# Memory stage with the maps ahead of the differences, rotary tables on GpSimd, and the scans in two parts

## The chip, the cores and the metric

The kernel runs on the eight cores of one Trainium2 chip. Each core works on its own half of one of four sequences, with no exchange between them. The metric is the device time in microseconds of the slowest core. A core has five engines with queues of their own: TensorE (PE, with its weight loads as PEld), VectorE (DVE), ScalarE (ACT), GpSimd (POOL) and SyncE (SP), which here only issues transfers. An engine works through its queue in the order of the program and meets the others at semaphores.

## What is computed

The reference is a mixer layer, then two layers of local attention with a gated feed-forward. Only the mixer is touched. Cut to what matters (`x` is layer-normalised; T = 1024 tokens a core, 256 channels, K = 4 decays, H = 2 heads, 2 slots of 128 cells):

```python
xn = rms_norm(x)
u = silu(causal_conv4(xn, conv_w)) * sigmoid(xn @ gate_w.T + gate_b)
inp = (u @ state_in_w.T).reshape(B, T, K, d)
s[t] = sigmoid(state_decay_logit) * s[t-1] + inp[t]          # per k and channel
long = s.reshape(B, T, K * d) @ state_out_w.T
ridx, widx = route(u @ read_bits_w.T), route(u @ write_bits_w.T)
for t in range(T):      # keys and values in cells, blended by the write gate
    keys, vals = mem_k[ridx[t]], mem_v[ridx[t]]
    read[t] = softmax(keys @ q[t] * scale) @ vals
    mem[widx[t], next_slot] += g[t] * (new[t] - mem[widx[t], next_slot])
y = x + gate_long * long + gate_mem * (read @ mem_out_w.T)
out = y + silu(rms_norm(y) @ mlp_up_w.T + b) @ mlp_down_w.T + b2
```

## The kernel before

**Stages.** `build_mixer` is the first block, `build_ffn` the second; between them all engines meet. In the mixer the tokens lie in 8 windows of 128. Only the last six are wanted at the output; they form two groups, windows 2 to 4 (`first`) and 5 to 7 (`second`).

**The front.** VectorE normalises each window into `XN` (L801), TensorE transposes it (`transposed`, L333), ScalarE copies it to `XNT` (L550). TensorE makes the gate products (L354) and VectorE the convolution (L816). ScalarE applies sigmoid to the gates and Silu to the convolution, VectorE multiplies both into `UT` (L828). The first constants (`ident`, `conv_w`, `cols`, `rowsv`, `flags`, `powsel`) share one semaphore, `s_c`, and TensorE, ScalarE, VectorE and GpSimd wait for all six.

**The state space.** Since the state is linear, the scan runs over `UT` itself: eight scans (4 decays by 2 halves of the channels, L776) on VectorE write `SS`, each over all 1024 tokens. The two projections become eight small maps, `Comb`: TensorE multiplies `state_in` by `state_out` (`state_maps`, L425), ScalarE evacuates (`maps`). `long(w)` then sums eight products of `SS` and `Comb` for one window (L435, written as 16 matmul instructions in the trace), and ScalarE scales it into `XN`.

**The memory.** Bits of the route come from `bit_sums` (L363), gates of retention from `keep_sums` (L370). `rows_written` spreads the cell numbers over all partitions, ScalarE copies them (L582), VectorE takes the parity of each write (`write_parity`, L841 to L843). `slots` on TensorE adds the parity into the cells; `cell_values` (L848 to L855) makes the values to be written and raises `kvm_done`. ScalarE's `cell_differences` (L600) and `read_differences` (L608) compare cells, VectorE's `chain` (L862, L864, with the identity repeated eight times, `IdT`), `last_weights`, `new_weights` and `old_weights` turn that into weights. Then window by window a `state_step` on TensorE (L447) and VectorE (L891 to L896) carries the memory on, `read_new` and `read_old` read it for one group, `gathered`, `scores` and `values` make the softmax, `memory_out` (L482 to L489) the product with `mem_out`, and `y_complete`, `squares`, `y_mean_squares`, GpSimd's `y_scale` (L729) and `y_normalised` (L950) the normalised `y`. Last come `ynT` and the first group's up-projection, `mlp_up` (L345). `State` lies in the buffer of `UT`.

**What sets the order.** It is written out by hand, engine by engine. Evacuations of TensorE's results by ScalarE go through a ring of two banks, `a_ps`, and those by VectorE through another, `d_ps`, so both engines follow one list of units, `mixer_units`. ScalarE does the maps in three parts around the two `cell_differences`; TensorE does them in three parts around the two `slots`. Before the second `long`s neither engine does `ynT`. On VectorE the last eight scans are done before the chain, and its last four instructions make the rotary tables for the attention (L993).

## Time and profile before

| | us |
|---|---|
| median of 3 runs (all runs 431.76 to 444.09) | 432.78 |
| profiled execution, its own time | 432.54 |
| its span on the slowest core (all cores 427.3 to 430.8) | 430.8 |
| TensorE busy in the span | 351.8 (82%) |
| VectorE busy | 285.4 (66%) |
| ScalarE busy | 213.0 (49%) |
| GpSimd busy | 111.8 (26%) |

The mixer fills the first 142.5 us or so of the span, a third of it; the shares above are means over both blocks. A timeline row gives the start in us, the duration, the engine and line, the operation, what it writes and reads, how many instructions are merged (their duration is then that from the first start to the last end) and in brackets the idle time of the engine before them and what ended it. The row of a stage gives busy time and number of instructions of each engine, then the granted clock of TensorE as a share of 2.4 GHz (0.50 is 1.2 GHz), the share of the DMA engines and GB/s.

### The profile page before, as it was taken

What the parts mean: (1) busy time and instruction counts of PE and PEld (TensorE: products, weight loads), DVE (VectorE), ACT (ScalarE), POOL (GpSimd) and SP (SyncE); (2) the same over time, 40 slices, a digit from 0 to 9 for tenths busy, and PEclk for the clock granted to TensorE, in tenths of its full rate; (3) what the DMA queues carried; (4) which work ended last, traced back from release to release, by engine and by line L of the source; (5) the groups of instructions that cost most, each with busy time, mean ns of one, the idle gap of its engine ahead of it and who ended that gap; (6) DMA issues with size and microseconds to landing.
All of it is one profiled execution on the core that took longest, in us unless ns stands there. A gap on an engine that the chain in (4) does not pass through costs nothing.

```text
span 430.8 us, 6344 instructions; the slowest of 8 cores (427.3 to 430.8 us)
## 1 busy us (share of the span) xinstructions
PE 351.8 (82%) x2236; PEld 276.5 (64%) x2236; DVE 285.4 (66%) x652; ACT 213.0 (49%) x522; POOL 111.8 (26%) x96
## 2 busy tenths in 40 slices
PE   0888459958679899987988877999887898879987
PEld 0425337855546567865877666979765677758785
DVE  5769999374226624489999765474589996554734
ACT  1475381210323424156886648445347786784441
POOL 3100000000045103565556001213366534012220
PEclk9999856968966999989999989999999999999999
DMA  7920005600000510030008040000000000000000
GB/s 151 253 67 2 1 0 156 189 0 1 2 0 0 116 66 0 2 114 1 2 2 277 12 118 11 7 0 2 2 1 2 1 2 8 6 9 12 14 27 24
DMA packets 14319, 17.85 MB, mean 41 GB/s; under 512 B 1474, under 2 KB 12716, under 8 KB 14288
## 3 DMA queue, kind: packets, MB, share of 16 engines
q1 hardware_dynamic: 14288, 17.45, 14.5%
q8 instruction: 18, 0.29, 0.3%
q14 instruction: 13, 0.11, 0.1%
HBM read 16.13 MB, written 0.66 MB: 39 GB/s over the span
## 4 chain that ended last, share of the span: by engine, by line
PE 27%; DVE 21%; issue 11%; ACT 6%; POOL 1%; DVEq 0%; ACTq 0%; POOLq 0%
PE d_ps L1413 5%; PE qk_ps L1389 4%; DVE SM L1782 4%; PE d_ps L1532 3%; PE a_ps L1420 2%; DVE HT L1860 2%; PE d_ps L1503 2%; PE o_ps L1481 2%; PE a_ps L1389 2%; PE a_ps L1398 2%; ACT SM L1581 2%; PE d_ps L1398 2%; PE d_ps L1456 1%; DVE QKr L1770 1%; DVE OT L1789 1%
## 5 line engine op out<-in xcount | busy, mean ns | idle before, releaser
L1652 POOL TENSOR_TENSOR Rn<-Ssum,Half 128x16 f32<-128x16 f32 (+1 forms) x11 | 30.7, 2794 | 71.1 <-DVE Ssum L1759 71.1
L1581 ACT ACTIVATE SM<-SM,Nb 128x256 f32<-128x256 f32 (+1 forms) x80 | 38.8, 488 | 16.2 <-DVE Nb L1782 16.1
L1389 PE MATMUL qk_ps<-Wqkv,XT 128*128 128x512 f32 x126 | 33.8, 419 | 6.0 <-DVE XT L1747 4.7
L1389 PEld LDWEIGHTS qk_ps<-Wqkv,XT 128*128 128x128 f32 x126 | 24.2, 197 | 12.6 <-issue 7.0
L729 POOL TENSOR_TENSOR m_Rd<-m_Rd,Half 128x3 f32<-128x3 f32 x2 | 1.7, 856 | 116.3 <-DVE m_Rd L782 116.3
L1782 DVE CUSTOM_DVE_ANT_0 SM<-d_ps,Mk 128x256 f32<-128x256 f32 (+1 forms) x80 | 28.0, 406 | 3.3 <-PE d_ps L1456 3.3
L1456 PE MATMUL d_ps<-KT,QT 64*128 64x128 f32 x304 | 22.3, 284 | 8.5 <-ACT KT L1547 5.5
L1662 POOL TENSOR_TENSOR Rd<-Ve,Half 128x1 f32<-128x1 f32 x10 | 5.5, 553 | 88.9 <-DVE Ve L1842 88.9
L1456 PEld LDWEIGHTS d_ps<-KT,QT 64*128 64x128 f32 x304 | 18.8, 187 | 13.9 <-issue 9.1
L1532 PE MATMUL d_ps<-W,HTlate 128*128 128x256 f32 (+1 forms) x120 | 24.8, 301 | 1.3 <-DVE HTlow L1715 1.2
L1481 PE MATMUL o_ps<-PT,V 128*64 128x128 f32 x304 | 21.4, 282 | 5.4 <-ACT PT L1547 5.4
L435 PE MATMUL m_a_ps<-m_Comb,SS 128*128 128x256 f32 x96 | 25.4, 433 | 0.5 <-issue 0.5
L1547 ACT ACTIVATE PT<-a_ps 128x512 f32<-128x512 f32 (+1 forms) x40 | 21.0, 572 | 9.7 <-PE a_ps L1468 9.6
L1656 POOL TENSOR_TENSOR QKr<-QKr,Stage 128x1024 f32<-128x1024 f32 (+1 forms) x11 | 25.1, 2279 | 0.0
L435 PEld LDWEIGHTS m_a_ps<-m_Comb,SS 128*128 128x128 f32 x96 | 21.0, 221 | 5.2 <-issue 1.5
L1398 PE MATMUL a_ps<-ZT,W 128*128 128x384 f32 (+3 forms) x144 | 22.4, 311 | 2.2 <-issue 2.2
L1398 PE MATMUL d_ps<-ZT,W 128*128 128x384 f32 (+3 forms) x144 | 23.7, 314 | 0.4 <-DVEq L1863 0.2
L1398 PEld LDWEIGHTS a_ps<-ZT,W 128*128 128x128 f32 (+1 forms) x144 | 20.3, 176 | 3.4 <-issue 2.6
L1566 ACT ACTIVATE Sq<-qk_ps 128x1024 f32<-128x1024 f32 (+1 forms) x11 | 10.9, 988 | 23.4 <-PE qk_ps L1389 23.4
L1398 PEld LDWEIGHTS d_ps<-ZT,W 128*128 128x128 f32 (+1 forms) x144 | 20.4, 176 | 3.0 <-DVEq L1863 1.9
L1481 PEld LDWEIGHTS o_ps<-PT,V 128*64 128x64 f32 x304 | 16.8, 139 | 8.7 <-issue 8.0
L1503 PE MATMUL d_ps<-Wo,OT 128*128 128x256 f32 x120 | 17.8, 301 | 5.3 <-DVE Nb L1782 5.3
(219 smaller groups left out, 856.2 us busy)
## 6 DMA issues: line engine op xcount, KB each, us to landing
Stage<-wqkv SPq DMA_DIRECT2D x2, 1536.0 KB, 9.2
W1Stage<-w SPq DMA_DIRECT2D x2, 1364.0 KB, 10.4
Stage<-w SPq DMA_DIRECT2D x2, 640.0 KB
m_X<-x SPq DMA_DIRECT2D x8, 128.0 KB, 3.8
MixerMlp<-state_in SPq DMA_DIRECT2D x1, 1024.0 KB, 10.9
MixerMlp<-state_out_t SPq DMA_DIRECT2D x1, 1024.0 KB, 13.4
MixerMlp<-up_wt SPq DMA_DIRECT2D x1, 1024.0 KB, 7.9
MixerMlp<-down_wt SPq DMA_DIRECT2D x1, 1024.0 KB, 10.2
```

The lines of the kernel that those rows point to most:

```text
L435: last = nc.tensor.matmul(bank[:, 0:D], SS[:, k, c, w * P:(w + 1) * P], Comb[:, k, c, :], start=(i == 0), stop=(i == K * NC - 1))
L1389: last = nc.tensor.matmul(bank, lhs[x][c], Wqkv[y][:, c, part * INNER:(part + 1) * INNER], start=(c == 0 and (x, y) == HIGH_LOW[0]), stop= ...
L1398: last = nc.tensor.matmul(bank[0:n, 0:tokens], W1[y][:, c, first:first + n], ZT[x][:, c, 0:tokens], start=(c == 0 and (x, y) == HIGH_LOW[0 ...
L1413: last = nc.tensor.matmul(bank[v, 0:D], sh.MixHid[g][:, m, t0:t0 + v.stop - v.start], sh.DownT[:, m, :], start=(m == 0), stop=(m == NU - 1))
L1456: mm = nc.tensor.matmul(banks[r][:, (2 * i + blk) * P:(2 * i + blk + 1) * P], QT[half, 2 * a + i, :], KT[half, two(w - 1 + blk), 2 * a + i ...
L1481: last = nc.tensor.matmul(o_ps[r * DH:(r + 1) * DH, pair * P:(pair + 1) * P], V[:, (w - 1 + blk) % 4, head * DH:(head + 1) * DH], PT[:, 2 ...
L1503: last = nc.tensor.matmul(bank[:, 0:D], OT[x][:, i, :], Wo[y][:, i, :], start=(i == 0 and (x, y) == HIGH_LOW[0]), stop=(i == NHP - 1 and ( ...
L1532: last = nc.tensor.matmul(bank[:, 0:D], HTparts[x][0:n, m, t0:t0 + P], W2[y][0:n, m, :], start=(m == 0 and (x, y) == HIGH_LOW[0]), stop=(m ...
L1581: last = nc.scalar.activation(s, s, ACT.Exp, bias=Nb[:, two(w), 2 * u + i:2 * u + i + 1], scale=-1.0, accum_out=Rs[:, two(w), head:head + 1])
L1652: nc.gpsimd.tensor_tensor(Rn[:, heads(w)], Ssum[:, heads(w)], Half[:, heads(w)], ALU.pow).then_inc(rn_done, 1)
L1656: nc.gpsimd.tensor_tensor(q, q, T2.rearrange("p a h d -> p (a h) d")[:, heads(w), :], ALU.add).then_inc(qkr_sum, 1)
L1782: last = nc.vector.tensor_tensor_reduce(SM[:, two(w), u, i, k, :], bank[:, i, k, :], mask[:, k, :], -QK_SCALE, -MASKED * 100, ALU.add, ALU ...
```

## The change

- `ident` raises a semaphore of its own, `s_id`; the other five constants keep `s_c`. TensorE waits for `s_id` alone. ScalarE does the eight `xnT` evacuations first, then waits for `s_c`.
- ScalarE takes the gates of both token groups before the Silus, not one before and one after. `IdT` is made after the maps.
- Maps: TensorE does three, `slots(0)`, three, `slots(1)`, two (before two, two, four). ScalarE evacuates all eight before `cell_differences`.
- The scans are cut at token 640, the end of the first group. The eight first parts stand where the scans stood. The eight second parts go on from the last column of the first and stand between VectorE's steps of the two reads: three behind `values(0)`, two behind `y_complete(0)`, one behind `y_mean_squares(0)`, two behind `scores(1)`.
- `long` of the second group waits for all sixteen; it goes behind `ynT` of the first group and two units of `mlp_up`, on TensorE and ScalarE. On VectorE `y_complete(0)`, `y_mean_squares(0)` and `y_normalised(0)` come ahead of `gathered(1)`.
- `State` has a buffer of its own.
- The rotary tables are made on GpSimd, behind `kvm_done`, not at VectorE's end.

```diff
-MAPS_FIRST, MAPS_BETWEEN, MAPS_LAST = range(0, 2), range(2, 4), range(4, K * NC)
+MAPS_FIRST, MAPS_BETWEEN, MAPS_LAST = range(0, 3), range(3, 6), range(6, K * NC)
+
+
+SCANNED = [slice(0, (MLP_GROUPS[0][-1] + 1) * P), slice((MLP_GROUPS[0][-1] + 1) * P, T)]
...
-    order += [("A", "long", w) for w in MLP_GROUPS[1]]
     order += [("A", "ynT", w) for w in MLP_GROUPS[0]]
     order += [("A", "up", 0, m) for m in range(UPS_FIRST)]
+    order += [("A", "long", w) for w in MLP_GROUPS[1]]
...
-        State = UT[:].rearrange("p c t -> p (c t)").rearrange("p (w a d) -> p w a d", w=NH, d=2 * KD)
+        State = sb("State", [P, NH, CELLS, 2 * KD])
...
-                for dst, src in ((Id[:], ident), (ConvW[:], conv_w), (Cols[:], cols), (Rv[:], rowsv), (sh.Flags[:], flags),
+                sp.dma_start(Id[:], ident).then_inc(s_id, 16)
+                for dst, src in ((ConvW[:], conv_w), (Cols[:], cols), (Rv[:], rowsv), (sh.Flags[:], flags),
...
-                    pe.wait_ge(ss_done, K * NC)
+                    pe.wait_ge(ss_done, K * NC * (1 + group_of(w)))
...
-                pe.wait_ge(s_c, 6 * 16)
+                pe.wait_ge(s_id, 16)
...
-                for w in second:
-                    long(w)
                 for w in first:
                     transposed("ynT", w, XN, yn_done, w - F + 1)
                 mlp_up(range(UPS_FIRST))
+                for w in second:
+                    long(w)
...
-                act.wait_ge(s_c, 6 * 16)
                 act.wait_ge(s_set, 1)
+                for w in range(NH):
+                    transposed("xnT", w, XNT, PAD + w * P)
+                act.wait_ge(s_c, 5 * 16)
                 nc.scalar.activation(Dec[:], DecL, ACT.Sigmoid).then_inc(dec_done, 1)
                 nc.scalar.activation(NegB[:], GateB[:, 0:1], ACT.Copy, scale=-1.0)
-                nc.scalar.activation(IdT[:], bcast(Id[:], 0, NH), ACT.Copy)
                 nc.scalar.activation(SelH[:], Sel[:], ACT.Copy).then_inc(sel_done, 1)
-                for w in range(NH):
-                    transposed("xnT", w, XNT, PAD + w * P)
-                gates(0)
+                for g in range(NG):
+                    gates(g)
                 warm(ACT.Silu)
...
                 warm(ACT.Sigmoid)
-                gates(1)
...
                 maps(MAPS_FIRST)
-                cell_differences(0)
                 maps(MAPS_BETWEEN)
-                cell_differences(1)
+                maps(MAPS_LAST)
+                act.wait_ge(s_id, 16)
+                nc.scalar.activation(IdT[:], bcast(Id[:], 0, NH), ACT.Copy)
+                for h in range(H):
+                    cell_differences(h)
                 for h in range(H):
                     read_differences(h)
...
-                maps(MAPS_LAST)
...
                 read_pieces(0)
+                warm(ACT.Exp)
                 read_weights(0)
                 read_pieces(1)
                 reads_transposed(0)
+                squares(0)
+                for w in first:
+                    transposed("ynT", w, YNT, (w - F) * P)
+                read_weights(1)
+                warm(ACT.Silu)
+                mlp_hidden(range(UPS_FIRST))
                 for w in second:
                     long(w)
-                read_weights(1)
-                squares(0)
-                warm(ACT.Silu)
-                for w in first:
-                    transposed("ynT", w, YNT, (w - F) * P)
-                mlp_hidden(range(UPS_FIRST))
                 reads_transposed(1)
...
+                pool.wait_ge(s_tab, 3 * 16)
+                pool.wait_ge(kvm_done, H * ASSOC)
+                for layer in range(DEPTH):
+                    for swap, tab in enumerate((sh.Cs, sh.Ss)):
+                        nc.gpsimd.tensor_tensor(sh.Tab[layer][swap][:], tab[:], bcast(sh.Qs[:, layer, swap], 0, NW + 1), ALU.mult)
...
-                def scans(which):
+                def scans(which, group=0):
+
+                    toks = SCANNED[group]
+                    n = toks.stop - toks.start
+                    if group:
+                        dve.wait_ge(ss_done, K * NC)
                     for i in which:
                         k, c = divmod(i, NC)
-                        nc.vector.tensor_tensor_scan(SS[:, k, c, :], bcast1(Dec[:, k:k + 1], T), UT[:, c, :], 0.0,
+                        before = SS[:, k, c, toks.start - 1:toks.start] if group else 0.0
+                        nc.vector.tensor_tensor_scan(SS[:, k, c, toks], bcast1(Dec[:, k:k + 1], n), UT[:, c, toks], before,
                                                      ALU.mult, ALU.add).then_inc(ss_done, 1)
...
                 values(0)
+                scans(range(0, 3), 1)
+                y_complete(0)
+                scans(range(3, 5), 1)
+                y_mean_squares(0)
+                scans(range(5, 6), 1)
+                y_normalised(0)
                 gathered(1)
                 scores(1)
-                y_complete(0)
+                scans(range(6, K * NC), 1)
                 values(1)
-                y_mean_squares(0)
-                y_normalised(0)
                 y_complete(1)
                 y_mean_squares(1)
                 y_normalised(1)
-                dve.wait_ge(s_tab, 3 * 16)
-                for layer in range(DEPTH):
-                    for swap, tab in enumerate((sh.Cs, sh.Ss)):
-                        nc.vector.tensor_tensor(sh.Tab[layer][swap][:], tab[:], bcast(sh.Qs[:, layer, swap], 0, NW + 1), ALU.mult)
```

## Rows read from the trace of the kernel before

**Rows 1.** Stages: stretch, length, busy PE, PEld, DVE, ACT, POOL, clock, DMA share, GB/s.
```profile
48.00:54.00 6.00, 0.09 (x1) 0.12 (x1) 5.57 (x11) 2.67 (x11) 0.00 (x0) 0.81 0.00 1
54.00:62.00 8.00, 3.67 (x8) 2.41 (x8) 8.00 (x6) 8.00 (x27) 0.00 (x0) 0.50 0.00 0
...
97.00:102.40 5.40, 4.14 (x16) 1.83 (x13) 4.26 (x10) 0.48 (x1) 0.00 (x0) 1.00 0.00 0
102.40:115.00 12.60, 12.26 (x49) 10.13 (x48) 0.42 (x1) 1.25 (x3) 0.00 (x0) 0.86 0.01 2
```

**Rows 2.** Timeline of VectorE.
```profile
9.30 2.83 DVE L801 TENSOR_SCALAR m_XN<-m_X,m_Mv,m_Rr 128x256 f32<-128x256 f32 x8
...
29.35 1.50 DVE L828 TENSOR_TENSOR m_UT<-m_UT,Stage 128x512 f32<-128x512 f32 x2 [2.61 <-ACTq L567]
...
39.61 0.46 DVE L841 TENSOR_SCALAR RowsHalf<-RowsHalf,m_Rv 128x1024 f16<-128x1024 f16 x1
...
54.96 6.65 DVE L776 TENSOR_TENSOR_SCAN SS<-m_Dec,m_UT 128x1024 f32<-128x1024 f32 x3
...
80.68 0.42 DVE L891 COPY m_UT<-m_d_ps 128x256 f32<-128x256 f32 x1 [5.82 <-PE m_d_ps L447]
...
95.33 0.83 DVE L938 TENSOR_REDUCE m_Rdv<-m_XNT 128x96 f32<-128x384 f32 x1
...
115.31 0.17 DVE L929 TENSOR_REDUCE m_Sm<-m_At 128x3 f32<-128x12 f32 x1 [12.36 <-ACT m_At L625]
...
140.68 1.48 DVE L993 TENSOR_TENSOR Ss<-Ss,Qs 128x768 f32<-128x768 f32 x1
```

**Rows 3.** Timeline of ScalarE.
```profile
12.41 0.63 ACT L550 ACTIVATE m_XNT<-m_a_ps 128x256 f32<-128x256 f32 x2
...
24.78 2.19 ACT L653 ACTIVATE m_UT<-m_HC 128x512 f32<-128x512 f32 x4
...
36.15 1.08 ACT L582 ACTIVATE RowsHalf<-m_rd_ps 128x512 f16<-128x512 f32 x2
...
51.33 2.17 ACT L600 ACTIVATE m_DC<-m_rd_ps,m_Col 128x127 f16<-128x127 f32 x8 [6.19 <-DVE m_Col L848]
...
141.85 0.66 ACT L550 ACTIVATE PT<-m_a_ps 128x256 f32<-128x256 f32 x2 [0.31 <-PE m_a_ps L333]
```

**Rows 4.** Timeline of TensorE.
```profile
10.76 1.11 PE L333 MATMUL m_a_ps<-Id,m_XN 128*128 128x128 f32 x4 [10.76 <-DMA m_Sel<-powsel]
...
16.59 9.27 PE L354 MATMUL m_a_ps<-m_XNT,m_GateT 128*128 128x512 f32 x16
...
31.17 1.91 PE L363 MATMUL m_d_ps<-m_UT,m_Wcat 128*36 128x512 f32 x4
...
42.75 1.97 PE L425 MATMUL m_a_ps<-MixerMlp 128*128 128x256 f32 x8
...
67.12 13.08 PE L435 MATMUL m_a_ps<-m_Comb,SS 128*128 128x256 f32 x48 [0.52 <-issue]
...
126.31 0.72 PE L482 MATMUL m_a_ps<-Id,m_Rdv 128*32 128x128 f32 x3
...
132.36 8.36 PE L345 MATMUL m_a_ps<-PT,MixerMlp 128*128 128x288 f32 x24
```

**Rows 5.** Instructions of single lines, with their durations in ns (least, median, most).
```profile
L993 DVE TENSOR_TENSOR Cos<-Cs,Qs x1: 945/945/945, 137.0 to 137.0; 128x768 f32<-128x768 f32 x1
L993 DVE TENSOR_TENSOR Sin<-Ss,Qs x1: 1484/1484/1484, 137.9 to 137.9; 128x768 f32<-128x768 f32 x1
...
L1793 DVE TENSOR_TENSOR Wo<-Stage,Wo x2: 2922/2922/2922, 206.8 to 332.5; 128x1024 fp32r<-128x1024 f32 x2
...
L1659 POOL TENSOR_TENSOR QKr<-QKr,Rn x11: 1042/1966/2073, 171.4 to 358.9; 128x1024 f32<-128x1024 f32 x10, 128x512 f32<-128x512 f32 x1
...
L950 DVE TENSOR_SCALAR m_XN<-m_XA,m_Rd x6: 804/811/881, 118.7 to 136.3; 128x256 f32<-128x256 f32 x6
```

**Rows 6.** Groups by line, 0 to 143 us: busy us, mean ns, idle before.
```profile
L557 ACT ACT_TABLE_LOAD x4 | 5.1, 1283 | 0.2
```

More of the change, by code:

```diff
@@ L263, in build_mixer @@
         old_ps = rd_ps[:, H:2 * H, 0:n * 2 * KD].rearrange("p h (a d) -> p h a d", d=2 * KD)
-        s_c, s_g, s_w0, s_w = sem("const"), sem("gate_weights"), sem("state_maps"), sem("weights")
+        s_id, s_c, s_g, s_w0, s_w = sem("identity"), sem("const"), sem("gate_weights"), sem("state_maps"), sem("weights")
         s_tab, staged = sem("tables"), sem("staged")
@@ L620, in read_weights @@
                 def read_weights(g):
-                    if g == 0:
-                        warm(ACT.Exp)
                     act.wait_ge(sc_done, g + 1)
@@ L723, in _ @@
                 nc.gpsimd.tensor_tensor(Rd[:], Ve[:, 0, :], Half[:, 0:NH], ALU.pow).then_inc(rd_done, 1)
-                pool.wait_ge(s_c, 6 * 16)
+                pool.wait_ge(s_c, 5 * 16)
+                pool.wait_ge(s_tab, 3 * 16)
[3 more added lines that the diff above has]
+                        nc.gpsimd.tensor_tensor(sh.Tab[layer][swap][:], tab[:], bcast(sh.Qs[:, layer, swap], 0, NW + 1), ALU.mult)
                 def y_scale(g):
@@ L802, in _ @@
                                             ALU.subtract, ALU.mult).then_inc(xn_done, 1)
-                dve.wait_ge(s_c, 6 * 16)
+                dve.wait_ge(s_c, 5 * 16)
                 dve.wait_ge(s_set, 1)
```

## The prediction

> **What bounds the kernel now.** Read the table of stages first. From 48 to 62 us VectorE is busy 5.57 of 6.00 and 8.00 of 8.00 us while TensorE does almost nothing at a granted clock that falls to 0.50; from 102.4 to 115 it is the other way round: TensorE 12.26 of 12.60 us, VectorE 0.42 [rows 1]. So the memory stage is a relay, and what counts is which engine holds the baton. The timelines by engine tell that. VectorE goes almost without a pause from 29.35 to 74.86 us, then waits 5.82 us for TensorE before its first state step at 80.68 [rows 2]: TensorE was in the first `long`, 67.12 to 80.20 [rows 4]. VectorE waits a second time, 12.36 us before 115.31, for ScalarE's `At` [rows 2], because ScalarE evacuates the second `long` first. Up to 29 us the front sets the pace: TensorE starts at 10.76 behind the last of six constants [rows 4]. At the end ScalarE stops at 142.51 (141.85 + 0.66) and VectorE's tables at 142.16 (140.68 + 1.48) [rows 2, 3], so the tables alone end nothing.
>
> **The sum** is made against the profiled execution, 432.54 us (span 430.8 and 1.7 around it); the median of the runs is 432.78, 0.24 above. Times below are of that trace, before, unless "now" is said for the changed kernel.
>
> **The front.** `ident` gets its own semaphore; SP's order of transfers is the same. TensorE now waits for XN(0), 9.30 + 0.41 = 9.7 us [rows 2], not 10.76. ScalarE evacuated the first transpose at 12.41 behind `Dec`, `NegB`, `IdT` and `SelH` [rows 3]; now at about 10.4. All eight follow at the old pace, so the gate matmuls move from 16.59 to about 14.7 and end near 24.0 instead of 25.86 (16.59 + 9.27) [rows 4]. `Dec`, `NegB` and `SelH` fall into ScalarE's wait for the first gate.
>
> But ScalarE now takes all four gates ahead of Silu. The last evacuation ends at about 24.7; a table load of 1.28 [rows 6] and the warm-up make 26.3; four Silus take 2.19 [rows 3], with the products (1.50 for two [rows 2]) behind them: the first half of UT is ready at about 28.2, the second at 29.6 (before: 29.35 + 1.50 = 30.85). `bit_sums(0)`, `keep_sums(0)` and `bit_sums(1)` run one after the other, four matmuls each, 1.91 in the row, 1.72 without the tail: 5.2 together. At full clock they end at 28.2 + 5.2 = 33.4, no earlier than before (31.17 + 1.91 = 33.08 [rows 4]). TensorE has then idled some 4.2 us. In the one long idle stretch of the trace the granted clock fell: 0.81 on the mean from 48 to 54, 0.50 after that [rows 1]. So I expect these sums to start at 1.2 GHz. Bounds: 0, if 2.4 GHz holds, and 5.2, if all of them run at half rate; I take 2.5, as the first `long` also came back from half rate while it ran: its 48 matmuls took 13.08 against 12.26 for the second, which itself began low. `bit_sums(1)` now ends at 35.9.
>
> From there to the last copy of the written rows it was 4.15 (36.15 + 1.08 - 33.08) [rows 3]; now 40.05. `write_parity` waits for that copy: 40.05 against 39.61 [rows 2]. Two shortened scans ahead of it gain nothing, since ScalarE's copy comes last there.
>
> **The middle.** A scan of 1024 tokens is 2.2 (6.65 for three) [rows 2]; 640 of them, with 0.08 fixed, 1.45. From 39.61 to 54.96 there were 15.35 us with two such scans in them, now 13.8: 53.8. But `slots(1)` now lies behind six maps instead of four. Maps began 5.5 us after the last copy (42.75 against 37.23) [rows 3, 4], now at 45.6; six at 0.985 (1.97 for two [rows 4]) and two `slots` of some 0.8 make 53.1, then `cell_values(1)` needs 2.0: 55.1. That is even with 54.96. The last three scans shrink from 6.65 to 4.3: 59.4 against 61.6. ScalarE copies all maps by 55.5; `IdT` (one of four instructions between 10.76 and 12.41 [rows 3, 4], so under 1.7) and the differences of one head (2.17 [rows 3]) end by 59.4, just in time for the chain.
>
> **The tables on GpSimd** are queued behind `kvm_done`, that is at 55.1, when VectorE starts those scans; nothing waits behind them on GpSimd until `y_scale`, 40 us later. Nearest rows: 128x512 took 1.04, 128x1024 1.97 [rows 5], so 128x768 about 1.5. What they cost VectorE is the main unknown, since no scan ran beside GpSimd here. Beside GpSimd's sums the later table products took 1.48 instead of 0.945, 0.54 lost each, and `Wo` 2.92 for 128x1024, where 0.945 x 1024/768 = 1.26 was due: 1.66 lost to one GpSimd instruction [rows 5]. Bounds for four instructions: 0.6 (the scans run freely beside them and only the last one meets the chain) and 4 x 1.66 = 6.6. A scan reads two operands of SBUF as these products do, and stands nearest to `Wo`, which met a long instruction: I take 1.45 each, 5.8, half on the scans and half on the chain.
>
> The page "SBUF — State Buffer" of the Trainium skill (section "SBUF: two separate sides") says that a GpSimd instruction and a VectorE one with two SBUF inputs share a port pair that one of them locks for its whole length. By that each table would cost its full 1.5, 6.0 in all, and the end would be 431.0; by the 0.54 of the later products alone, 2.2 in all, the sum gives 427.2. The trace agrees with the lock in `Wo`'s 1.66, and no run here shows it for a scan.
>
> So the scans end at 59.4 + 2.9 = 62.3; chain and weights take the old 13.25 (61.6 to 74.86) and another 2.9: 78.45. TensorE's first `long` starts at 62.3 and takes 13.1: 75.4, hidden. The first state step moves from 80.68 to 78.45: **2.2 gained**; TensorE's stall is gone and VectorE is late instead. On SP the three loads behind the last map and the `Stage` load behind the old-read weights are released earlier or as early; none ended a wait in this stretch. A `State` of its own costs no instruction.
>
> **The tail**, in old times (subtract 2.2). Values(0) ends at 96.16 (95.33 + 0.83) [rows 2]. On VectorE come three scans of 384 tokens (0.9 each: 98.8), y_complete(0), which waits for TensorE until about 102.2, two scans (104.0), the mean and one scan (105.0), y_normalised(0) at 0.81 each [rows 5] (107.5), gathered(1) and scores(1), most of the 4.26 busy between 97 and 102.4 [rows 1], with 0.7 for GpSimd's residual sums beside them (111.9), and two scans (113.7). ScalarE does Exp, a table load of 1.28 [rows 6] and the first hidden unit: 114.4. Only then can the second `long` start, 12 us later than the 102.4 of before [rows 1]; TensorE does `ynT` and two `up` units in the gap. It takes 12.3 to 13.1, to 127.2, and memory_out(1), at 126.31 before [rows 4], follows: 0.9 late. It finds a high clock, worth some 0.4. The rest, 8.36 of `up` [rows 4] and the transposes, stays. So **0.5 lost**: VectorE's 12.36 us wait goes, but the path still holds the same `long`, now behind VectorE's line. Taking 5.15 of tables off VectorE's end gives 0, since ScalarE ends at 142.51 anyway; were ScalarE quicker, they would have counted.
>
> 432.54 - 2.2 + 0.5 = **430.8 us**.
>
> **Rivals.**
> Tables beside the scans (0.28): they cost 0.6. Then VectorE is ready at 59.4 + 13.25 + 0.6 = 73.3 and TensorE's `long` ends at 72.5: 7.4 gained, less 0.5, 425.6; with the clock kept high in the sums 2.5 less, 423.1. For it: VectorE's broadcast `Dec` is one column, a small read. Against it: the 1.66 of `Wo`.
> The clock holds (0.10): sums at 2.4 GHz, tables in turns, 428.3. Against it: 0.50 after the idle stretch at 48 [rows 1].
> Nothing reaches the end (0.12): TensorE, waiting for VectorE's weights after its `long`, falls to 1.2 GHz and does the first reads at half rate; that can eat the 2.2 whole: 433.0. For it: the 3 us that it would wait, 75.4 to 78.45. Against it: the state steps keep it at work in between.
> Slower (0.05): the low clock of the sums lasts until `slots(1)`. TensorE's work from `bit_sums(0)` to there is at full rate at least 5.2 for the three sums, 1.7 for `keep_sums(1)`, 5.9 for six maps and 1.6 for the slots, 14.4; half rate adds as much, of which 2.5 are counted: 430.8 + 11.9 = 442.7. It decides if 0.50 still stands when the projections begin (about 39 us): `cell_values(1)` waits for `slots(1)` already, so each further microsecond counts. For it: the clock stayed at 0.50 from 54 to 62 although TensorE worked 3.67 us there [rows 1].
>
> **The numbers.** The forecast has 0.45, with 427.2 to 434 of its own (tables 2.2 to 6.6, clock 0 to 5.2, both seldom at one end). The first rival's high-clock third (0.09) and the quicker half of the rest (0.10) lie under 423.9, that is faster by over 2%, about what a measurement of this kernel can tell from no change: 0.19. Slower by over 2% (441.2): the 0.05, and 0.02 for a low clock and long tables together. Within 2%: 0.74. The range for 8 in 10, from the lower half of the first rival to a stacked low clock: 423 to 436.
>
> **What would show it.** ScalarE's Silus at about 26 us, `bit_sums(0)` near 28 and a clock of 0.50 around 30; `write_parity` near 40; `slots(1)` behind six maps, VectorE waiting for it; scans of 1.45 that read 2.5 to 3 where the tables run, and tables of 1.5 to 3; the first `long` done before VectorE's weights; the second at about 112 us of the new trace; VectorE idle at the stage's end, and the stage ending near 141. Wrong it would be if scans and tables overlap without growing, or if the sums run at full rate.

## The result, and the profile after

The changed kernel took 441.5 us (median of 4; 438.75 to 442.77) beside 438.09 us for the kernel before (median of 4; 431.76 to 444.09). The ratio is 1.0225, interval 1.0168 to 1.0282, which is neither clearly slower nor the same. The forecast was 430.8 with a range of 423 to 436, so the number lies outside. That ratio can't be understood without one thing: in every execution of the changed kernel there, at least one pair of neighbouring cores had its granted TensorE clock cut to 0.81 for long stretches of the feed-forward and attention, while the kernel before was compared by executions that, by their times (431.76 to 432.78), had none. The kernel was therefore timed twice more, on other chips, as two of the experiments: 0.9966 (0.9936 to 0.9996), and, where hardly any execution had a cut, 433.21 against 432.78, 1.0006 (0.9997 to 1.0015). By itself the change makes no difference that matters.

The first comparison's profile of the changed kernel shows both kinds of core side by side. The view of its cores:

```profile
core 4: 430.6 us, clock 0.944
...
core 6: 436.6 us, clock 0.886
```

The table of stages for core 6 and then for core 4 (stretch, length, busy PE, PEld, DVE, ACT, POOL, clock, DMA share, GB/s):

```profile
138.00:146.00 8.00, 7.89 (x36) 5.51 (x37) 4.95 (x8) 2.76 (x1) 0.19 (x1) 1.00 0.68 178
147.00:205.00 58.00, 53.74 (x234) 40.96 (x232) 30.11 (x74) 22.37 (x49) 22.62 (x13) 0.81 0.08 24
209.00:306.00 97.00, 90.15 (x676) 78.74 (x675) 63.55 (x166) 57.97 (x143) 24.46 (x18) 0.81 0.16 48
307.00:436.00 129.00, 111.01 (x874) 94.34 (x873) 86.26 (x227) 74.99 (x194) 42.23 (x29) 0.99 0.03 9
```
```profile
150.00:200.00 50.00, 44.94 (x219) 34.35 (x217) 28.21 (x72) 20.30 (x47) 20.62 (x13) 1.00 0.08 26
212.00:300.00 88.00, 76.64 (x627) 65.50 (x626) 61.05 (x159) 55.41 (x140) 23.03 (x17) 0.98 0.17 52
```

From its feed-forward on, core 6 runs at 1.00 until 146 us, at 0.81 until 306, and near 1.00 again; core 4 runs the same stretches at 0.98 to 1.00. Core 6 began its feed-forward at 138.1 us, earlier than core 4 (141.5), and ended 6 us later. None of this lies where the change was made, so what follows is read on core 4, the longest without a cut. It spans 430.6, against 430.8 for the longest core before (core 7). The cores of one execution differ: the first state step stands at 78.80 to 80.95 over the eight cores, and before at 76.96 to 80.68. So a difference of one or two us between two single cores says little, unless the other cores show it too.

VectorE on core 4 (start, length, line, operation, count, idle before):

```profile
57.36 7.37 DVE L792 TENSOR_TENSOR_SCAN SS<-m_Dec,m_UT 128x640 f32<-128x640 f32 x3
64.65 2.76 DVE L878 SCALAR_TENSOR_TENSOR m_HC<-m_DC,m_KeepRow 128x1024 f32<-128x1024 f16 x1
67.45 3.78 DVE L880 TENSOR_TENSOR_SCAN m_XNT<-m_HC,m_IdT 128x1024 f32<-128x1024 f32 x1
71.15 1.19 DVE L878 SCALAR_TENSOR_TENSOR m_HC<-m_DC,m_KeepRow 128x1024 f32<-128x1024 f16 x1
72.38 2.29 DVE L880 TENSOR_TENSOR_SCAN m_XNT<-m_HC,m_IdT 128x1024 f32<-128x1024 f32 x1
74.59 3.66 DVE L887 TENSOR_SCALAR MemE<-m_Rv,m_Col,m_XNT 128x128 f32<-128x128 f32 x14
...
80.95 0.41 DVE L907 COPY m_State<-m_d_ps 128x256 f32<-128x256 f32 x1
...
89.62 1.02 DVE L922 TENSOR_TENSOR m_HC<-m_rd_ps,m_Left 128x384 f32<-128x384 f32 x2 [4.37 <-PE m_rd_ps L476]
...
130.96 0.42 DVE L959 TENSOR_TENSOR m_XA<-m_d_ps,m_XA 128x256 f32<-128x256 f32 x1 [11.37 <-PE m_d_ps L493]
```

The 5.82 us that VectorE waited before its first state step [rows 2] are gone: 80.95 has no idle time in front. Yet the step is 0.27 later than before (the medians of the eight cores, 79.9 and 79.7, say the same). The same pair of instructions stands twice in the chain, once at 2.76 and 3.78 us, once at 1.19 and 2.29: the first pair, and the scans ahead of it, ran beside the tables. GpSimd's timeline:

```profile
57.61 2.83 POOL L734 TENSOR_TENSOR Cos<-Cs,Qs 128x768 f32<-128x768 f32 x1 [45.24 <-DVE m_KVM L871]
...
66.29 2.79 POOL L734 TENSOR_TENSOR Ss<-Ss,Qs 128x768 f32<-128x768 f32 x1
```

They end at 69.08, inside the first chain scan, and the second pair is quick again. ScalarE's front and TensorE's timeline:

```profile
10.89 1.28 ACT L554 ACT_TABLE_LOAD   x1 [10.89 <-PE m_a_ps L337]
12.19 0.66 ACT L554 ACTIVATE m_XNT<-m_a_ps 128x256 f32<-128x256 f32 x2
...
26.39 1.28 ACT L561 ACT_TABLE_LOAD   x1
...
27.92 2.19 ACT L655 ACTIVATE m_UT<-m_HC 128x512 f32<-128x512 f32 x4
30.12 1.28 ACT L561 ACT_TABLE_LOAD   x1
```
```profile
29.98 2.81 PE L367 MATMUL m_d_ps<-m_UT,m_Wcat 128*36 128x512 f32 x4 [4.41 <-issue]
32.71 2.71 PE L374 MATMUL m_a_ps<-m_UT,m_Wkeep 128*128 128x512 f32 x4
35.35 1.91 PE L367 MATMUL m_d_ps<-m_UT,m_Wcat 128*36 128x512 f32 x4
...
46.92 4.51 PE L429 MATMUL m_a_ps<-MixerMlp 128*128 128x256 f32 x12
...
64.78 12.37 PE L439 MATMUL m_a_ps<-m_Comb,SS 128*128 128x256 f32 x48 [7.59 <-DVE SS L792]
...
83.80 2.81 PE L464 MATMUL m_rd_ps<-m_KVM,m_W 128*128 128x130 f32 x12
...
118.00 10.60 PE L439 MATMUL m_a_ps<-m_Comb,SS 128*128 128x256 f32 x48 [1.46 <-ACT HT L554]
...
133.29 6.09 PE L349 MATMUL m_a_ps<-PT,MixerMlp 128*128 128x288 f32 x24
...
141.53 3.64 PE L1429 MATMUL d_ps<-MixerMlp,HT 128*32 128x256 f32 x16 [0.79 <-DVEq L1695]
```

Here a table load of 1.28 us stands ahead of ScalarE's first evacuation; before, ScalarE's first load stood at 1.68, in its wait for the constants:

```profile
1.68 1.28 ACT L641 ACT_TABLE_LOAD   x1 [1.68 <-POOL x_out L717]
```

TensorE idles 4.41 us before `bit_sums(0)`, which takes 2.81 instead of the 1.91 of the third group; the first `long` is over at 77.15, so it no longer sets the end; and the second `long` and the last `up` units take 10.60 and 6.09, against 12.26 and 8.36 before [rows 1, 4]. The feed-forward begins at 141.53, 1.35 earlier than on the longest core before (142.88).

### The profile page after: what moved, and what is told of

Same layout as the page of the kernel before. It is cut to its first block, busy times and chain, and to the rows that moved or that the text cites. A ratio compares the mean times of both kernels' runs of the same rounds, so it can differ in the third digit from the quotient of the medians.

```text
span 436.6 us, 6352 instructions; the slowest of 8 cores (427.7 to 436.6 us)
## 1 busy us (share of the span) xinstructions
PE 364.3 (83%) x2236; PEld 289.3 (66%) x2236; DVE 284.0 (65%) x656; ACT 214.8 (49%) x523; POOL 122.2 (28%) x100
## 4 chain that ended last, share of the span: by engine, by line
PE 39%; DVE 16%; issue 7%; ACT 5%; POOL 1%; DVEq 0%; ACTq 0%; POOLq 0%
PE qk_ps L1405 6%; PE d_ps L1429 5%; PE a_ps L1414 4%; PE o_ps L1497 3%; PE d_ps L1548 3%; PE a_ps L1436 3%; DVE SM L1798 3%; PE d_ps L1519 3%; PE a_ps L1405 3%; PE d_ps L1472 2%; DVE HT L1876 2%; PE d_ps L1414 2%; PE a_ps L1398 2%; ACT SM L1597 2%; PE a_ps L1484 2%
## 5 line engine op out<-in xcount | busy, mean ns | idle before, releaser
L1405 PE MATMUL qk_ps<-Wqkv,XT 128*128 128x512 f32 x126 | 37.4, 452 | 4.5 <-DVE XT L1763 3.9
L1405 PEld LDWEIGHTS qk_ps<-Wqkv,XT 128*128 128x128 f32 x126 | 27.1, 221 | 11.6 <-issue 5.9
L1472 PE MATMUL d_ps<-KT,QT 64*128 64x128 f32 x304 | 24.6, 305 | 7.5 <-ACT KT L1563 5.0
L1472 PEld LDWEIGHTS d_ps<-KT,QT 64*128 64x128 f32 x304 | 20.8, 205 | 13.2 <-issue 9.2
L1497 PE MATMUL o_ps<-PT,V 128*64 128x128 f32 x304 | 22.9, 296 | 4.7 <-ACT PT L1563 4.7
L1414 PE MATMUL a_ps<-ZT,W 128*128 128x384 f32 (+3 forms) x144 | 23.7, 324 | 2.0 <-issue 2.0
L1414 PEld LDWEIGHTS a_ps<-ZT,W 128*128 128x128 f32 (+1 forms) x144 | 21.6, 190 | 3.3 <-issue 2.4
L1497 PEld LDWEIGHTS o_ps<-PT,V 128*64 128x64 f32 x304 | 17.8, 146 | 8.2 <-issue 7.1
L1484 PE MATMUL a_ps<-Id,SM 128*128 128x128 f32 x152 | 22.9, 295 | 0.1
L337 PE MATMUL m_a_ps<-Id,m_XN 128*128 128x128 f32 x28 | 7.5, 401 | 17.2 <-DVE m_XN L817 9.7
```

Source lines behind the costliest of these rows:

```text
L1405: last = nc.tensor.matmul(bank, lhs[x][c], Wqkv[y][:, c, part * INNER:(part + 1) * INNER], start=(c == 0 and (x, y) == HIGH_LOW[0]), stop= ...
L1414: last = nc.tensor.matmul(bank[0:n, 0:tokens], W1[y][:, c, first:first + n], ZT[x][:, c, 0:tokens], start=(c == 0 and (x, y) == HIGH_LOW[0 ...
L1472: mm = nc.tensor.matmul(banks[r][:, (2 * i + blk) * P:(2 * i + blk + 1) * P], QT[half, 2 * a + i, :], KT[half, two(w - 1 + blk), 2 * a + i ...
L1484: last = nc.tensor.transpose(bank[:, j * P:(j + 1) * P], SM[:, two(w), u, i, blk, :], Id[:])
L1497: last = nc.tensor.matmul(o_ps[r * DH:(r + 1) * DH, pair * P:(pair + 1) * P], V[:, (w - 1 + blk) % 4, head * DH:(head + 1) * DH], PT[:, 2 ...
```

## The experiments

Theory: in the middle the tables on GpSimd hold VectorE by about 6 us, and taking all gates ahead of the Silus costs some 4 to 5 us through the idle TensorE and its low clock; the two eat what the shorter scans and the freed wait give. Rival: the change brings the cut clock, and its own costs are small. Spans below are those of cores without a cut, the longest of each execution.

**The whole again**, without an edit, beside the next three.

> The changed kernel unaltered, beside the kernel before. Theory A: on a core whose granted clock is not cut the span is that of before within 2 us (427 to 431), because what the shorter scans save is given back on the way; the longer time of the slowest core comes only from pairs of cores whose granted clock sits at 0.81 from about 146 to 306 us, and the change has no part in which executions have such a pair: they turn up as often in the kernel before. Then the ratio of the two times comes out at 0.99 to 1.005. Rival B: the change brings the cut about, by a TensorE that now runs at full clock from the second long into the feed-forward; then nearly every execution of this kernel has such a pair and clearly fewer of the kernel before, ratio 1.015 to 1.025.

Longest core 430.0 to 431.1 (kernel before there: 430.4 to 432.2); ratio 0.9966 (0.9936 to 0.9996). On its own the change is worth some 1.5 us there by the ratio; one execution of the kernel before that counts in it, 435.7 us, has a cut pair (0.885 and 0.893), and without it about 1.1 would be left. Pairs of cores were cut in 10 of 13 executions, and in 9 of 17 of the kernel before.

**Tables back on VectorE**, behind values(1), so that its wait for `memory_out(1)` covers them.

```diff
-                for layer in range(DEPTH):        # GpSimd
-                    ... nc.gpsimd.tensor_tensor(sh.Tab[layer][swap][:], ...)
                 values(1)
+                for layer in range(DEPTH):        # VectorE
+                    ... nc.vector.tensor_tensor(sh.Tab[layer][swap][:], ...)
                 y_complete(1)
```

> One part undone: the four tables go back to VectorE, behind values(1), where it stood idle for 11.4 us in the changed kernel's trace. Theory A (GpSimd's tables hold up VectorE on the path): the last three scans take 4.3 instead of 7.4 us and the chain's first two instructions 3.5 instead of 6.5, the first state step comes 5 to 6 us earlier than 80.95, and spans of cores whose clock is not cut fall to 422 to 426. Rival (the tables were hidden, TensorE's first long would have ended at 77 in any case): state step at 79 or later, spans 428 to 431.

**Gates in two parts as before**, tables left on GpSimd.

```diff
-                for g in range(NG):
-                    gates(g)
+                gates(0)
                 ... (Silu)
                 warm(ACT.Sigmoid)
+                gates(1)
```

> One part undone: ScalarE again takes the gates of the first tokens, then the Silus, then the other gates; the rest as changed. Theory A (TensorE's idle stretch of 4.4 us and the half clock behind it delay the route's bits): bits(1) back from 37.3 to about 34.3, write_parity from 41.4 to about 38, slots(1) at full clock, the first state step 3 to 5 us earlier than 80.95, spans 425 to 428. Rival (the gates' order only moves slack): write_parity earlier, but the state step within 1 us of 80.95 and spans 428 to 431.

**Both edits together.**

> Both undone: tables on VectorE behind values(1), gates of the two token groups around the Silus; maps first, scans in two parts, the new order of the second long and the early identity stay. Theory A: the two gains lie one behind the other on VectorE's line, so they add: first state step at 70 to 73, spans of uncut cores 418 to 422, some 2.5% under the kernel before. Rival (TensorE's first long takes VectorE's place at once): state step not under 75, spans 423 to 427.

The longest core without a cut spans 424.9 to 427.1, 425.6 to 426.3 and 420.1 to 421.7: 4 to 5, 5, and 10 us less than the whole. For the gates and for both that is as expected. With the tables alone half of the spans lie above the 422 to 426 expected, although the state step came 5.9 us earlier, as told. VectorE's timeline for each, tables_late (core 6), gates_split (core 3) and both (core 4):

```profile
57.60 4.25 DVE L787 TENSOR_TENSOR_SCAN SS<-m_Dec,m_UT 128x640 f32<-128x640 f32 x3
...
75.02 0.42 DVE L902 COPY m_State<-m_d_ps 128x256 f32<-128x256 f32 x1
```
```profile
52.12 7.38 DVE L792 TENSOR_TENSOR_SCAN SS<-m_Dec,m_UT 128x640 f32<-128x640 f32 x3
...
75.72 0.42 DVE L907 COPY m_State<-m_d_ps 128x256 f32<-128x256 f32 x1
```
```profile
53.15 4.25 DVE L787 TENSOR_TENSOR_SCAN SS<-m_Dec,m_UT 128x640 f32<-128x640 f32 x3
...
64.20 3.66 DVE L882 TENSOR_SCALAR MemE<-m_Rv,m_Col,m_XNT 128x128 f32<-128x128 f32 x14
...
71.62 0.42 DVE L902 COPY m_State<-m_d_ps 128x256 f32<-128x256 f32 x1 [0.97 <-PE m_d_ps L451]
...
77.40 1.02 DVE L917 TENSOR_TENSOR m_HC<-m_rd_ps,m_Left 128x384 f32<-128x384 f32 x2 [1.46 <-PE m_rd_ps L476]
```

The tables alone move the length of the scans (7.37 and 7.38 with them, 4.25 without), the gates alone their start (57.4 and 57.6 against 52.1 and 53.2). The two causes are apart and add. It is so on all cores: the first state step stands at 79.1 to 81.5 in whole_again, at 74.0 to 76.5 with the tables undone, at 74.1 to 75.9 with the gates undone, and at 68.7 to 71.6 with both. From the last scans to the weights it is 17.23 us with the tables (57.36 to 74.59) and 11.05 without (53.15 to 64.20): the tables cost VectorE 6.2, on every core alike.

**Tables on GpSimd while VectorE waits.** This separates "the engines take turns" from "GpSimd is slow at this".

```diff
                 y_with_residual(0)
+                pool.wait_ge(rdv_done, 2)
+                for layer in range(DEPTH):
+                    ... nc.gpsimd.tensor_tensor(sh.Tab[layer][swap][:], ...)
                 y_scale(1)
```

> The run called both with the four tables on GpSimd after all, but behind VectorE's second sum of the values, when VectorE waits about 8 us for memory_out. This measures the tables' own length on GpSimd with nothing beside them. In the changed kernel they took 2.79 to 2.99 us each beside scans and chain, and cost VectorE 6.1. If the two engines took turns there, one table alone takes about 1.5 us, four end some 6 us after they begin, inside VectorE's wait, and the span stays that of both (420.9 at its slowest core). If GpSimd needs 2.8 for a table whatever VectorE does, four take 11.5 us, reach into the normalisation of the second half, and hold the second y_scale on GpSimd until about 119, still hidden; then the loss of VectorE was no turn-taking but a slowdown by another cause.

GpSimd's timeline (core 0):

```profile
106.69 1.80 POOL L750 TENSOR_TENSOR Cos<-Cs,Qs 128x768 f32<-128x768 f32 x1 [5.65 <-DVE m_Rdv L954]
108.45 1.82 POOL L750 TENSOR_TENSOR Sin<-Ss,Qs 128x768 f32<-128x768 f32 x1
```

A table alone takes 1.80 to 1.82, nearer to the 1.5 of taking turns than to 2.8, and four end at 113.8, inside VectorE's wait for `memory_out`, 11.37 us long here too. 420.32 us, ratio 0.9715 (0.9694 to 0.9736). So the placement beside the scans was the fault, not GpSimd's own speed. Beside the scans the two engines must have taken turns for most of the time: four tables alone are 7.2 us, and VectorE lost 6.2. The Trainium skill, page "SBUF — State Buffer", section "SBUF: two separate sides", says that a GpSimd instruction and a VectorE one with two SBUF inputs share a port pair that one of them locks for its whole instruction. By that rule an estimate of VectorE's loss is the full 7.2, and the trace comes within 1 us of it.

The longest core spans 417.4 to 419.4, where the span of both was expected (420.1 to 421.7). The feed-forward begins alike in the two (126.5 to 130.2 and 126.5 to 130.0 us over the cores), so the 2 to 3 us arise behind the stage; they ran on different chips, and the cause stays open.

**Whole scans**, on top of both: what the split itself brings.

```diff
-SCANNED = [slice(0, ...), slice(..., T)]
+SCANNED = [slice(0, T)]
-                    pe.wait_ge(ss_done, K * NC * (1 + group_of(w)))
+                    pe.wait_ge(ss_done, K * NC)
-                scans(range(0, 3), 1)      # and the three calls behind it
```

> The run called both with every scan whole again: 1024 tokens at once, ahead of the state steps, none behind the first reads; the second long product still stands behind the first two `up` units. Each whole scan takes 0.7 to 0.8 us more. Ahead of the state steps three of them lie bare on the path (6.65 instead of 4.25) and two before the columns, where VectorE waited 1.9 us anyway: the first state step comes 2.4 to 3 us later. Behind the reads VectorE does without 7.7 us of second parts, of which the stretch up to the second long product holds about 3 bare. If that is right the split moves about as much work as it saves, and a core with an uncut clock spans 420 to 422 at its slowest (both: 420.9). If the split is worth its saving ahead of the state steps, it spans 423.5 to 424.

The ratio is 0.9767 (0.9726 to 0.9809). The longest core spans 422.0 to 425.6, above the 420 to 422 expected, but cores 0 to 3 had short cuts on this chip. On cores 4 to 7, without one, the longest spans 420.4 to 421.9, as expected and as in both (420.1 to 421.7, on another chip). VectorE and TensorE on core 5:

```profile
54.12 6.65 DVE L787 TENSOR_TENSOR_SCAN SS<-m_Dec,m_UT 128x1024 f32<-128x1024 f32 x3
...
73.92 0.42 DVE L902 COPY m_State<-m_d_ps 128x256 f32<-128x256 f32 x1
```
```profile
105.74 10.60 PE L439 MATMUL m_a_ps<-m_Comb,SS 128*128 128x256 f32 x48 [1.15 <-ACT HT L554]
```

Over the eight cores the median state step comes 4.0 later than in both (74.0 against 70.1), where 2.4 to 3 were expected; the second `long` starts 2.0 later (106.2 against 104.2) and the feed-forward 1.5 (130.9 against 129.4). So behind the reads about half of what the split saves is paid back before the second `long`, not all, and of the rest the spans show nothing at the end.

**A quicker version**: both, with the Sigmoid table loaded before the first transpose, and the maps 2, 2, 4 around the slots.

```diff
                 act.wait_ge(s_set, 1)
+                warm(ACT.Sigmoid)
-MAPS_FIRST, MAPS_BETWEEN, MAPS_LAST = range(0, 3), range(3, 6), range(6, K * NC)
+MAPS_FIRST, MAPS_BETWEEN, MAPS_LAST = range(0, 2), range(2, 4), range(4, K * NC)
-                maps(MAPS_LAST)
                 ... (IdT)
-                for h in range(H):
-                    cell_differences(h)
+                cell_differences(0)
+                maps(MAPS_LAST)
+                cell_differences(1)
```

> The changed kernel with the tables on VectorE behind the last values, the gates in two parts with the Silus between them (as in the run called both), and two more edits: ScalarE loads the table of Sigmoid before it waits for the first transpose, and the maps go 2, 2, 4 around the two slots, with the first head's differences behind four of them. In the run called both, the load of 1.28 us stood in front of the first evacuation, and VectorE waited 0.68 and 1.26 us for the columns of the two slots. By the sum the front gains 1.3 and the middle 1.9: the first state step moves from 71.6 to about 68.5, and a core with an uncut clock spans about 418 (417 to 419.5 at its slowest) instead of 420.9. The rival: VectorE's chain then waits for ScalarE's differences instead, or the front for something else; each would leave about half, 419.5 to 421.

> The quickest version so far (tables on VectorE at the end of its line, gates in two parts, the table of Sigmoid loaded early, maps 2, 2, 4 around the slots), beside the changed kernel and the kernel before on the same chip. It was 0.969 of the kernel before. Cores without a cut should span 415 to 420 here too; if pairs of cores are cut, their spans grow by 7 to 10 us as in the other kernels and the gain over an equally cut kernel before stays at 11 to 13 us.

0.9693 (0.9657 to 0.9728), and on the next chip 419.73 against 432.78, 0.9708 (0.9692 to 0.9724): faster than the kernel before, and on that chip than the changed kernel too (433.21). In swift_third (core 5) ScalarE's first evacuation stands at 10.93 with no load ahead, and the first state step at 68.69, as told. The longest core there spans 417.6 to 418.8, within the expected 415 to 420; on the chip of the first of these two runs, where short cuts fell on some cores, it was 419.8 to 422.0, above the 419.5 expected, and on cores 4 to 7, without cuts, 415.4 to 417.5. But the earlier step hardly reaches the end: tables_idle, without these two edits (and with the tables on GpSimd), spans 417.4 to 419.4 on the same chip as the second. Over the cores the step stands at 66.2 to 68.7 against 68.7 to 71.9 and the feed-forward begins at 123.5 to 126.7 against 126.5 to 130.2, some 3 us earlier, yet the median span is 416.1 against 416.8. What follows takes 290.7 to 291.5 us against 287.4 to 289.6, so the rest is given back behind the stage; where, was not read.

**The clock.** Three runs ask what brings the cut. One fills the 4.88 us in which TensorE of the kernel before waited behind its second `long`; one makes TensorE of the changed kernel wait ahead of its last `up` units; one counts once more.

```diff
                 for w in second:                      # filled: the kernel before
                     long(w)
+                pe.wait_ge(sc_done, 2)
+                for i in range(22):
+                    nc.tensor.matmul(rd_ps[:, 0, 0:D], ...)
```
```diff
                 memory_out(1)                         # pause: the changed kernel
+                pe.wait_ge(yn_done, NF)
                 mlp_up(range(UPS_FIRST, NU))
```

> The kernel before, with 22 matmuls of 128x256 on TensorE behind the second long product, into a bank that is free; their results are not used. They take some 4.6 us at full clock and fill the 4.9 us in which TensorE waited for the normalised tiles (114.7 to 119.5). By the sum the granted clock no longer falls at 115 and again near 130, the last `up` units take 6.1 instead of 8.4 us, and a core with an uncut clock spans 428 to 430 instead of 430.8; if the clock falls all the same, 431. On the cut clock: if an uninterrupted stretch of TensorE at full clock ahead of the feed-forward brings the cut of pairs of cores to 0.81, its share rises from about half to over 0.8 of the executions; if the cut comes whatever the kernel does, the share is that of the kernel before in the same call.

> The changed kernel with one more wait on TensorE: its last `up` units (the second call of mlp_up) wait until VectorE has normalised all six wanted tiles. So TensorE stands idle for some microseconds shortly before the feed-forward. By the sum: the wait lasts from the end of memory_out (133.3 us in the changed kernel's trace) to about 138, and the units after it run at 6.1 (full clock) to 9 us (partly half clock), so the feed-forward begins 5 to 8 us later and a core with an uncut clock spans 435 to 439 us (430.6 without the wait). On the cut clock: in the changed kernel TensorE goes from about 117 us at full clock straight into the feed-forward, and 16 of its 19 executions so far had at least one pair of cores cut to 0.81 of the clock. If that uninterrupted stretch is what brings the cut, its share falls to that of the kernel before (about half) or lower; if the cut comes whatever the kernel does, the share is that of the kernel before in the same call.

> The changed kernel once more, to count. So far pairs of cores had their clock cut to 0.81 for long stretches of the feed-forward in 16 of its 19 executions and in 11 of 21 of the kernel before, on two chips; on a third chip in 1 of 17 of the kernel before. If the change itself brings the cut, its share here is well above that of the kernel before in this call; if the chip brings it, both shares are alike, high or low. Cores without a cut should span 427 to 431, within 1 us of the kernel before's at their slowest.

Executions with a pair of cores below a mean clock of 0.91:

| chip of | kernel before | changed kernel and its variants |
|---|---|---|
| the first comparison | 2 of 4 (by their times, 443.4 and 444.09; their cores are not on record) | 6 of 6 |
| whole_again, tables_late, gates_split, both | 9 of 17 | 10 of 13, 6 of 6, 5 of 6, 4 of 5 |
| filled, pause, swift, unsplit | 1 of 17 | 3 of 12, 1 of 6, 0 of 6, 0 of 4 |
| whole_third, tables_idle, swift_third | 1 of 15 | 0 of 11, 0 of 4, 0 of 5 |

The cut goes with the chip and not with the kernel alone: the changed kernel has it in 10 of 13 executions on one and in 0 of 11 on another. Each chip was used at one time only, so the chip and the hour can't be told apart. On the first two chips it had it more often than the kernel before. Whether the change adds to it there stays open: on the chips where filled, pause and whole_third ran, the cut was too rare to tell.

The times of the two edits still say something. Filled: 1.0059 (1.0027 to 1.0090), 2.6 us slower where 1 to 3 us of gain were expected. The 22 matmuls took 9.66 us, not the 4.6 expected, since each is two instructions at this type; TensorE overran its wait by about 5 us. On core 5 TensorE, then VectorE:

```profile
114.28 9.66 PE L535 MATMUL m_rd_ps<-MixerMlp 128*128 128x256 f32 x44
...
132.65 6.09 PE L346 MATMUL m_a_ps<-PT,MixerMlp 128*128 128x288 f32 x24
...
142.82 3.75 PE L1417 MATMUL d_ps<-MixerMlp,HT 128*32 128x256 f32 x10 [2.72 <-DVEq L1683]
```
```profile
140.98 1.48 DVE L997 TENSOR_TENSOR Ss<-Ss,Qs 128x768 f32<-128x768 f32 x1
```

The overrun came back in the stage: the last `up` units begin at 132.65, where the longest core before has 132.36 [rows 4], and run at full rate (6.09 for 8.36). But then TensorE waits 2.72 us for VectorE, whose tables end at 142.46, and the feed-forward begins at 142.82, as before (142.88). The time shows behind it. On cores 4 to 7, without a cut, the feed-forward begins at 140.1 to 142.8 us (before 139.3 to 142.9), and what follows takes about 291 us on three of them, before about 288 on all four. Pause: 1.0132 (1.0105 to 1.0159) of the kernel before; on core 4 the wait was 4.71 us, and the 24 instructions behind it took 8.92 instead of 6.09. A wait of 4.7 us thus cost 7.5 in the stage. That is at the upper end of the expected 5 to 8; over all, 1.3% are 5.7 us.

## Why the prediction was wrong, and where it was right

**The number** fell outside by a case that the prediction doesn't have: the cut clock. The runs shown had 444.09 next to 431.76 us, and the step that failed was to make the sum against one execution of 432.54 and to set the upper end at 436, which puts a cut at nothing without asking what the 444.09 was. In its place the runs showed pairs of cores at 0.81 for 160 us: in that comparison they span 436.5 to 440.8 where the longest other cores span 429.1 to 430.9. What brings a cut stays open. For cores that keep their clock the sum gave -1.7; measured were -1.5 (0.9966) and +0.3 (1.0006). "Within 2%" was right there, but by luck: on core 4, beside core 7 before, the state step came 2.5 later than told, the tail from there ran 2.1 better, and 1.2 were lost behind the stage, where nothing was expected.

**The front** was expected to begin evacuating at 10.4; it began at 12.19. The step overlooked that ScalarE's first table load, hidden at 1.68 before, moves with `Dec`: now it stands in front of the first copy (1.28). It also took TensorE's start 0.45 too early (10.15). The Silus came at 27.92 instead of 26.3. The idle stretch (4.41 for 4.2) and the low clock came as told, though the sums began near full rate (0.90 from 30 to 31 us) and fell to 0.50 from 31 to 34; the price was 1.6 (2.81 + 2.71 - 1.91 - 1.98), not 2.5. `write_parity` stood at 41.43 for 40.05.

**The middle** took maps at 0.985 each. Six maps lay ahead of `slots(1)` as expected, but the first three took 4.51, not 2.96 (a clock of 0.50 from 48 to 51.3). The last scans began at 57.36 instead of 55.1. That is 2.3 late: 1.4 from the front, the rest here.

**The tables** cost VectorE 6.2 where 5.8 was told, half on the scans (7.37 - 4.25 = 3.1) and half on the chain, as told. The nearest row, the long product at 1.66 [rows 5], was the right one to choose; the rival that they run beside the scans fell. Their own length was 1.81 alone (told 1.5), 2.8 to 3.0 beside VectorE. The state step stands at 80.95, not 78.45: the 2.2 us gain was lost to the 2.3 of front and maps and the 0.4 of the tables, less some 0.2 in other terms.

**The third rival came true in part, beside the forecast and not instead of it.** On core 4 TensorE, done with its `long` at 77.15, waited for VectorE, and its first reads ran at half rate: 2.81 for the first twelve matmuls. `gathered(0)` waited 4.37, so that from the state step to it were 8.67 us, against 5.78 in both (71.62 to 77.40), where the reads took 1.50:

```profile
74.00 1.50 PE L464 MATMUL m_rd_ps<-m_KVM,m_W 128*128 128x130 f32 x12
```

I had given the rival the full 2.2 or nothing; it costs 2.9 on this core. On cores 0, 2 and 5 the reads took 2.01 to 2.26, and on 1, 3, 6 and 7 they ran at full rate (1.50). The slower rival, a low clock from the sums to `slots(1)`, fell: `bit_sums(1)` already ran at full rate (1.91), and before `slots(1)` only the maps met a low clock again.

**The tail** was mis-sized with the wrong sign: 0.5 lost was told. From 80.95, 0.27 late, the stage still ended at 141.17 (140.51 + 0.66 on ScalarE) where it was 142.51. So 1.6 were gained, with the 2.9 of the reads inside. The order is as told, VectorE's line and then the `long` at 118.00 (112 told, plus 2.5 and 2.9). But the reorder lets TensorE run from there to the feed-forward without a long idle stretch: `long` 10.60 for the told 12.3 to 13.1, the `up` units 6.09 for 8.36. The step "the rest stays" failed. The `up` units show it on seven of the eight cores; the `long` takes 10.60 on cores 0, 4 and 5 alone, and 12.4 to 12.5, as told, on the others. From the state step to the feed-forward the median of the eight cores is 59.2 us, before 62.1, so 2.9 less.

**Behind the stage** nothing was expected to change. The feed-forward began 1.35 earlier on core 4 (141.53), yet what follows took 289.1 us (430.6 - 141.53) against 287.9 before (430.8 - 142.88). The timelines of TensorE, kernel before (core 7) and changed (core 4), show a place in the attention:

```profile
142.88 7.29 PE L1413 MATMUL d_ps<-MixerMlp,HT 128*32 128x256 f32 x32 [0.79 <-DVEq L1679]
...
191.89 4.46 PE L1389 MATMUL qk_ps<-Wqkv,XT 128*128 128x512 f32 x12 [1.59 <-DVE XT L1747]
...
201.99 1.16 PE L1456 MATMUL d_ps<-KT,QT 64*128 64x128 f32 x16 [1.77 <-ACT KT L1547]
204.17 3.02 PE L1389 MATMUL qk_ps<-Wqkv,XT 128*128 128x512 f32 x12 [1.02 <-DVE XT L1747]
```
```profile
190.57 3.05 PE L1405 MATMUL qk_ps<-Wqkv,XT 128*128 128x512 f32 x12 [1.60 <-DVE XT L1763]
...
200.69 1.42 PE L1472 MATMUL d_ps<-KT,QT 64*128 64x128 f32 x16 [3.21 <-ACT KT L1563]
202.87 5.46 PE L1405 MATMUL qk_ps<-Wqkv,XT 128*128 128x512 f32 x12 [0.77 <-DVE XT L1763]
```

The first products run at full rate now (3.05 for 4.46), TensorE then waits longer for ScalarE (3.21 for 1.77), and the next group runs at 1.2 GHz: 5.46 for 3.02. That gives back what the stage had gained on this core. Not every core does so: without a cut what follows takes 287.2 to 289.6 us over the cores, and before 287.8 to 289.5. It is read from the traces; no run undoes it alone.

## What to carry to other kernels

Work moved to an idle engine is free only where its neighbours are idle too: four products on GpSimd cost VectorE 6.2 us beside its scans, and inside one of its waits, 50 us later, nothing that its timeline shows. Taking a function's calls together gains nothing by itself: all gates ahead of the Silus left a table load on either side of these (26.39 and 30.12; before 23.25 and 26.99), and made TensorE idle for 4.41 us, with the work behind it at the low clock; undone, the first state step came 5 us earlier. A gain inside a stage need not reach the end: swift_third began its feed-forward some 3 us earlier than tables_idle and ended less than 1 us earlier. And before a forecast is made, look at the spread of the runs that are shown: a kernel whose executions lie 12 us apart has a case that no sum of instructions holds.

## What the runs showed of the hardware that was not expected

A clock cut to 0.81, between the two levels of the gate, came on pairs of neighbouring cores (0 and 1, 2 and 3, and so on): some 8 us after the feed-forward began (138.1 to 146.2 on core 6), for 160 us, in most executions on one chip and in hardly any on another with the same program. On the chip of filled and pause it came in short stretches on the cores of one die, as in this row of pause's core 0:

```profile
158.00:165.50 7.50, 7.50 (x21) 4.41 (x20) 2.49 (x9) 2.24 (x4) 1.06 (x2) 0.81 0.01 3
```

The Trainium skill, page "TensorE: Matmul & The Clock Gate", section "Seeing it yourself", tells of a limit on current that takes the clock to 13/16, 0.8125, once three cores of a die run dense matmuls, and then on the whole die. The level agrees; here it took in most cases a single pair while the other pair of the die kept its clock (8 of the 10 executions of whole_again with a cut; in the other two a whole die), and on the last of four chips all eight cores ran without it in 34 of 35 executions.

Matmuls that nobody needs were cheaper than they are long: 9.66 us of them, in a wait of 4.88, left the start of the feed-forward where it was, since what followed in the stage ran at the full clock, and cost 2.6 us of the whole, which show behind the stage.
